# One-hot loop of an expert routing: places by one tensor op on VectorE, rows split over three engines

**Profiler page.** How to read it: one execution, slowest core, us unless ns; L and a number is a source line. 1 busy time by engine, 2 the same in 40 slices (tenths; PEclk the granted TensorE clock), 3 DMA queues, 4 the chain that set the end, 5 groups by cost and what they waited for, 6 DMA issues and landing times. The chain is left out here.

```text
span 1605.4 us, 35777 instructions
## 1 busy us (share of the span) xinstructions
PE 1293.8 (81%) x9368; PEld 1127.5 (70%) x9369; DVE 1028.7 (64%) x2892; ACT 866.9 (54%) x2779; POOL 935.7 (58%) x973
## 2 busy tenths in 40 slices
PE   5724999999999936888888766824999999999936
PEld 4712999999999825455555445812999999999925
DVE  4698444444444478699999997697444444444478
ACT  4645556555565555544444324745555555555555
POOL 4301677677767521798888655401677767767521
PEclk8855999999999957899999997955999999999967
DMA  7510111111111162000000000300111111111165
GB/s 179 179 51 10 44 45 45 45 45 46 44 42 48 37 164 55 1 2 0 0 0 0 1 1 20 86 1 9 43 47 45 45 45 45 46 42 48 37 161 164
DMA packets 83287, 78.88 MB, mean 49 GB/s; under 512 B 11425, under 2 KB 72481, under 8 KB 82849
## 3 DMA queue, kind: packets, MB, share of 16 engines
q1 hardware_dynamic: 65824, 42.04, 9.3%
q0 software_dynamic: 17408, 36.24, 7.8%
HBM read 47.28 MB, written 30.97 MB: 49 GB/s over the span
## 5 line engine op out<-in xcount | busy, mean ns | idle before, releaser
L1004 DVE TENSOR_TENSOR act_t<-silu,psum 128x512 f32<-128x512 f32 x272 | 187.0, 688 | 298.5 <-ACT silu L596 297.7
L738 POOL DMA_INDIRECT out_dram<-slot_out,scatter_now x272 | 270.0, 993 | 163.9 <-DVE slot_out L1009 77.7
L731 POOL DMA_INDIRECT slot_h<-h_dram,gather_now x272 | 271.5, 998 | 87.4 <-issue 70.2
L406 PE MATMUL psum<-slot_ht,ln 128*128 128x128 f32 x2176 | 300.1, 281 | 10.0 <-DVE ln L999 3.6
L409 PE MATMUL psum<-slot_ht,ln_t 128*128 128x128 f32 x2176 | 289.2, 276 | 0.0
L417 PE MATMUL psum<-w_down,act_t 128*128 x2176 | 287.6, 275 | 1.2 <-DVE act_t L1004 1.2
L406 PEld LDWEIGHTS psum<-slot_ht,ln 128*128 128x128 f32 x2176 | 266.6, 193 | 26.2 <-DVE ln L999 26.0
L409 PEld LDWEIGHTS psum<-slot_ht,ln_t 128*128 128x128 f32 x2176 | 266.7, 193 | 0.0
L417 PEld LDWEIGHTS psum<-w_down,act_t 128*128 128x128 f32 x2176 | 264.8, 192 | 1.6 <-issue 1.6
L596 ACT ACTIVATE silu<-psum 128x512 f32<-128x512 f32 x272 | 161.8, 595 | 171.7 <-PE psum L409 171.7
L999 DVE COPY ln<-w_gate 128x512 f32 x272 | 115.4, 425 | 129.4 <-PE psum L409 125.5
(11 more groups left out here) (182 smaller groups left out, 2178.2 us busy)
## 6 DMA issues: line engine op xcount, KB each, us to landing
wide<-out_dram SPq DMA_DIRECT2D x64, 264.0 KB, 3.2
h_dram<-h SPq DMA_DIRECT2D x32, 256.0 KB, 2.3
slot_h<-h_dram,gather_now POOLq DMA_INDIRECT x272, 2.5
out_dram<-slot_out,scatter_now POOLq DMA_INDIRECT x272, 2.3
out_x<-x SPq DMA_DIRECT2D x16, 256.0 KB, 3.0
w_gate<-in_wg SPq DMA_DIRECT2D x1, 2048.0 KB, 7.8
w_up<-in_wu SPq DMA_DIRECT2D x1, 2048.0 KB, 12.3
w_down<-in_wd SPq DMA_DIRECT2D x1, 2048.0 KB, 16.7
```

Source lines behind the costliest of these rows:

```text
L406: pe.matmul(psum[:, 1 + u % 2, c * P:(c + 1) * P], gate_now[:, u % 2, c * P:(c + 1) * P], slot_ht[:, u % 2, :], start=True, stop=True)
L731: pool.indirect_dma_start(out=slot_h[:, u % 4, :], out_offset=None, in_=h_dram[:, :], in_offset=bass.IndirectOffsetOnAxis(ap=gather_now[:, ...
L738: pool.indirect_dma_start(out=out_dram[:, :], out_offset=bass.IndirectOffsetOnAxis(ap=scatter_now[:, u:u + 1], axis=0), in_=slot_out[:, u ...
L1004: dve.tensor_tensor(act_t[:, u % 2, :], silu[:, u % 2, :], psum[:, 3 + u % 2, :], ALU.mult).then_inc(act_done, 1)
```

**Old kernel.**

| what | value |
|---|---|
| median of 3 runs | 1607.11 us (1606.3 to 1613.33) |
| the profiled execution | 1607.2 us, span 1605.4 us |
| loop of layer one, first DVE operation to DVE's first read of the sums | 99.50 to 140.03 us |
| loop of layer two, first DVE operation | 1065.18 us |
| granted TensorE clock, 99.5 to 161.5 us | 0.52 |
| DVE, place of one column (L950), 128x128 f16 | 192 times, mean 252 ns |
| DVE, row of one column (L951), 128x136 f16 | 192 times, mean 314 ns |
| busy over the span | PE 81%, DVE 64%, Pool 58%, ACT 54% |

**Computes.**

```python
def _L0_ffn_ref(s, ...):                      # 8192 tokens of 128, E = 8 experts, TOP_K = 2
    h = rmsnorm(x @ W_in.T, in_norm_w)
    logits = h @ Wr.T
    _, idx = jax.lax.top_k(logits + expert_bias, TOP_K)
    g_topk = jax.nn.softmax(jnp.take_along_axis(logits, idx, axis=-1), axis=-1)
    ...
    for e in range(8):                        # the kernel computes only the chosen experts
        oe = rmsnorm(silu(h @ Wg[e].T) * (h @ Wu[e].T) @ Wd[e].T, enorm_w[e])
        out = out + gates[:, e:e + 1] * oe
    return rmsnorm(out, out_norm_w) @ W_out.T

x = x + 0.5 * _L0_ffn_ref(_layernorm(x), ...)
x = x + _L0_attn_ref(_layernorm(x), ...)
x = x + 0.5 * _L0_ffn_ref(_layernorm(x), ...)
```

**Change tried.** One DVE tensor op compares the iota with the places of four columns at once, for which the places are first copied to f16 (`slots_half`, once in each layer). DVE keeps the scaled row of column 0, Pool makes those of columns 1 and 2, ACT that of column 3. ACT makes no places any more. TensorE waits for a further semaphore, `pool_rows`, ahead of each quad.

```diff
 # TensorE
                     pe.wait_ge(hot_ready, layer * PAIR_QUADS + j + 1)
+                    pe.wait_ge(pool_rows, layer * PAIR_QUADS + j + 1)
 # ScalarE
-                    if u == 1:
-                        act_e.activation(place_distance[:, :], iota_half[:, 0:P], ACT.Abs, scale=-1.0, bias=slots[:, pair:pair + 1])
...
-                    if u == 1:
-                        act_e.activation(hot_place[:, 4 * u + 3, :], place_distance[:, :], ACT.Relu, scale=-1.0, bias=ones[:, 0:1])
 # GpSimd
+                def hot_rows(j):
+                    u = j % 2
+                    wait(pool, hot_used, layer * PAIR_QUADS + j - 1)
+                    for k in (1, 2):
+                        pair = 4 * j + k
+                        last = pool.tensor_scalar(hot_row[:, 4 * u + k, :], iota_half[:, :], tiles[:, pair:pair + 1],
+                                                  row_here[:, pair:pair + 1], ALU.is_equal, ALU.mult)
+                    last.then_inc(pool_rows, 1)
+                pool.wait_ge(route_pe, 2 * layer + 2)
+                turns(PAIR_QUADS, [(0, hot_rows)])
 # VectorE
+                then(dve.tensor_copy(slots_half[:, :], pair_place[:, :, :].rearrange("p w t -> p (w t)")))
                 def one_hots(j):
...
-                    if u == 0:
-                        dve.tensor_scalar(hot_place[:, 4 * u + 3, :], iota_half[:, 0:P], slots[:, 4 * j + 3:4 * j + 4], None, ALU.is_equal)
-                    for k in range(3):
-                        pair = 4 * j + k
-                        dve.tensor_scalar(hot_place[:, 4 * u + k, :], iota_half[:, 0:P], slots[:, pair:pair + 1], None, ALU.is_equal)
-                        last = dve.tensor_scalar(hot_row[:, 4 * u + k, :], iota_half[:, :], tiles[:, pair:pair + 1],
-                                                 row_here[:, pair:pair + 1], ALU.is_equal, ALU.mult)
-                    last.then_inc(hot_ready, 1)
+                    dve.tensor_tensor(hot_place[:, 4 * u:4 * u + 4, :], iota_half[:, 0:P].unsqueeze(1).broadcast_to([P, 4, P]),
+                                      slots_half[:, pair:pair + 4].unsqueeze(2).broadcast_to([P, 4, P]), ALU.is_equal)
+                    dve.tensor_scalar(hot_row[:, 4 * u, :], iota_half[:, :], tiles[:, pair:pair + 1],
+                                      row_here[:, pair:pair + 1], ALU.is_equal, ALU.mult).then_inc(hot_ready, 1)
```

More of the change, by code:

```diff
@@ L155, in build @@
         hot_place, hot_row = sb("hot_place", [P, 8, P], F16), sb("hot_row", [P, 8, SLOT_TILES], F16)
-        tile_distance, place_distance = sb("tile_distance", [P, 2, SLOT_TILES], F16), sb("place_distance", [P, P], F16)
+        tile_distance, slots_half = sb("tile_distance", [P, 2, SLOT_TILES], F16), sb("slots_half", [P, TOP * TILES], F16)
         row_here, less_row = sb("row_here", [P, TOP * TILES]), sb("less_row", [P, TOP * TILES])
@@ L224, in build @@
         hot_ready, hot_used, distance_ready = sem("hot_ready"), sem("hot_used"), sem("distance_ready")
-        act_rows, centred, first_scaled = sem("act_rows"), sem("centred"), sem("first_scaled")
+        act_rows, pool_rows, centred, first_scaled = sem("act_rows"), sem("pool_rows"), sem("centred"), sem("first_scaled")
         gathered = [sem(f"gathered{k}") for k in range(4)]
@@ L547, in ffn @@
                 tiles = pair_tile[:, :, :].rearrange("p w t -> p (w t)")
-                slots = pair_place[:, :, :].rearrange("p w t -> p (w t)")
                 def last_of_quad(j):
@@ L708, in ffn @@
                 end_stage(pool, stage)
+                tiles = pair_tile[:, :, :].rearrange("p w t -> p (w t)")
+                def hot_rows(j):
[8 more added lines that the diff above has]
+                turns(PAIR_QUADS, [(0, hot_rows)])
                 end_stage(pool, stage + 1)
@@ L938, in ffn @@
                 dve.memset(row_of[:, :], -1.0).then_inc(route_pe, 1)
-                slots = pair_place[:, :, :].rearrange("p w t -> p (w t)")
                 tiles = pair_tile[:, :, :].rearrange("p w t -> p (w t)")
+                then(dve.tensor_copy(slots_half[:, :], pair_place[:, :, :].rearrange("p w t -> p (w t)")))
                 def one_hots(j):
-                    u = j % 2
+                    u, pair = j % 2, 4 * j
                     wait(dve, hot_used, layer * PAIR_QUADS + j - 1)
-                    if u == 0:
-                        dve.tensor_scalar(hot_place[:, 4 * u + 3, :], iota_half[:, 0:P], slots[:, 4 * j + 3:4 * j + 4], None, ALU.is_equal)
-                    for k in range(3):
-                        pair = 4 * j + k
-                        dve.tensor_scalar(hot_place[:, 4 * u + k, :], iota_half[:, 0:P], slots[:, pair:pair + 1], None, ALU.is_equal)
-                        last = dve.tensor_scalar(hot_row[:, 4 * u + k, :], iota_half[:, :], tiles[:, pair:pair + 1],
-                                                 row_here[:, pair:pair + 1], ALU.is_equal, ALU.mult)
-                    last.then_inc(hot_ready, 1)
+                    dve.tensor_tensor(hot_place[:, 4 * u:4 * u + 4, :], iota_half[:, 0:P].unsqueeze(1).broadcast_to([P, 4, P]),
+                                      slots_half[:, pair:pair + 4].unsqueeze(2).broadcast_to([P, 4, P]), ALU.is_equal)
+                    dve.tensor_scalar(hot_row[:, 4 * u, :], iota_half[:, :], tiles[:, pair:pair + 1],
+                                      row_here[:, pair:pair + 1], ALU.is_equal, ALU.mult).then_inc(hot_ready, 1)
                 turns(PAIR_QUADS, [(0, one_hots)])
```

**Estimate beforehand.** The prediction took VectorE to bound the loop at 1.245 us a quad; 2 x 0.40 + 0.55 + 0.05 makes 1.40 us, 10 us more over 64 quads, plus under 1 us for copying places: sum 1617, forecast 1616 us, range 1586 to 1644.

**Outcome.** New time over old: 1.0377, so slower.

The changed kernel takes 1669.12 us (median of 4 runs, 1667.42 to 1672.0), the kernel before 1610.2 us over the runs beside it (1606.3 to 1613.33). The ratio is 1.0377, 95% interval 1.0351 to 1.0404: slower by 3.8%.

What follows compares the result with a forecast made beforehand.

Steps and rivals of the forecast that it cites:

- The loop is bound by VectorE and lies on the path: Routing loops: VectorE runs without a gap, 1.245 us a quad, about 80 us for 64 quads, and the expert stage waits.
- DVE and ACT alone would need under 1 us: Changed loop, per quad: DVE's tensor op 0.69 us plus row 0.31 us, under 1 us; ACT 0.89 us.
- Pool and DVE get in each other's way: Changed loop: DVE's tensor op and Pool's operations run one after the other, adding 0.55 us a quad.
- A Pool row costs 0.40 us: Changed loop: each of Pool's two rows a quad takes 0.40 us, estimated from a 459 ns two-input Pool row.
- The other two terms: Changed loop, per quad besides Pool's two rows: 0.55 us for the overlap with DVE and 0.05 us for DVE's row.
- The way to the other side: Loop: short Pool operations slip in beside DVE, ACT paces at 0.89 us, 23 us return, 1584 us; faster by over 0.5%: 0.32.

**Why the prediction was wrong.**

**The main cause.** The loop now runs at the pace of Pool, at 2.11 us a quad instead of 1.245, and the two loops take 54.8 us longer together, of 61.6 us between the profiled spans. The loss has two parts. With DVE's tensor op reading its iota from PSUM, and all else the same, Pool's row cost 813 ns and the loops took 51.78 us each instead of 67.95 (the kernel 1633.52 us): so 32.3 us of the 54.8 come from Pool and DVE excluding each other. The other 22.5 us are Pool's own price, two rows of 0.81 us in a quad where all of DVE's work had taken 1.245 us.

**The loop is bound by VectorE and lies on the path: right.** Its change of 54.8 us came through to the end.

**DVE and ACT alone would need under 1 us: borne out.** In the changed kernel DVE's tensor op took 0.70 us and its row 0.36 us, and DVE sat idle for 1.12 us in each quad. With the tensor op kept and all three rows on DVE the loops took 41.69 us against 40.53 before: the tensor op is no loss to speak of.

**Pool and DVE get in each other's way: right, with the victim exchanged.** The prediction read off the mix stage that a DVE op with two SBUF inputs waits for Pool, and put 0.55 us a quad on it. In the loop Pool's row was the one that grew, from 0.81 to 1.32 us, 0.51 us a quad; with one row on Pool it grew by 0.33 us only. In the mix stage DVE's op had started 0.11 us after Pool's; in the loop it started 0.01 us after Pool's row, and that row was held up. Whether the lead is what decides was not tested. The Trainium skill, page "SBUF — State Buffer", section "Who interferes with whom", says that a DVE instruction with two SBUF inputs contends with a Pool instruction that reads SBUF, and one with at most one SBUF input, outside the modes that use both ports, doesn't. This case's traces agree: with two SBUF inputs Pool's rows took 1060 ns on the mean, with one of the two in PSUM 813 ns, and 812 ns with DVE idle.

**A Pool row costs 0.40 us: the step that failed.** It was estimated from Pool's f32 multiply of two tensors, 459 ns for 128x128, less something for the missing second input. Run by itself the row op took 812 ns, and a two-tensor multiply of the same 136 columns 416 ns. Count of inputs is the wrong measure: the scalar op has two arithmetic operations and two pointer scalars, and its price was 355 ns plus 3.4 ns a column, while constants in place of the pointer scalars saved 0.14 us and one operation with one pointer scalar 0.18 us. Two rows at 0.41 us too little are 0.82 us a quad. The other two terms were a little too high, 0.51 us instead of 0.55 for the overlap and nothing instead of 0.05 for DVE's row, which runs beside Pool's. So a quad came out 0.71 us longer than forecast, 2.11 instead of 1.40 us, which is 45 us over 64 quads, of the 53 us between the 1616 us forecast and the 1669.12 us measured. The rest lies mainly outside the loops, on which the forecast put nothing. The Trainium skill, page "GPSIMD Engine Reference", section "4.1 Engine selection", calls Pool's one-input work roughly line-rate; here a Pool copy of 136 columns took 303 ns, but the scalar op 812 ns where DVE did the same row in 0.31 us, so for this op the measurement differs, and it decides.

**The way to the other side**, in which Pool's operations slip in beside DVE and ACT sets the pace at 0.89 us, needed short Pool operations and fell with the same step (its 1584 us also lay just below the stated range, which began at 1586). With one row on Pool the loops did get shorter, 36.91 us, and the kernel took 1606.35 us, 0.9997 of the time before (0.9983 to 1.0011): an attention of 347.7 instead of 343.0 us took most of the gain of 7.2 us.

**What lies outside the loops.** 6.8 us of the span's difference lie outside the loops, 4.3 us of them in the attention, whose code did not change: it took 343.0 us twice in the kernel before and 347.3 and 347.5 us in the changed one. There too Pool and DVE exclude each other. A DVE division with two SBUF inputs takes 0.28 us when it starts 0.05 us ahead of a long Pool operation and 2.28 us when it starts 0.05 us after it; twelve divisions were held up for that long in the changed kernel and ten in the kernel before, and the longer turns account for the 4.3 us. In the kernel before, the granted clock was 1.2 GHz for 3.4 us just where the two others went through, and in the changed kernel it was 2.4 GHz there. Whether that is the reason was not tested; why the clock differed there and where the remaining 2.5 us come from stay open.

**What to carry to other kernels.**

Before work is moved to Pool, price the very operation, with its scalars and its count of arithmetic steps: a price taken from another kind of Pool operation was off by a factor of two, and a scalar op cost twice a two-tensor multiply of the same width. Then add what the neighbour on DVE costs it: a DVE op with two SBUF inputs beside Pool's reads lengthened Pool's work (1060 ns a row), and an input moved to PSUM took that away (813 ns). Where an engine gets a share of each turn, give it no more than the present pace: one 1.14 us row of Pool fitted into a quad of 1.245 us, two did not. A faster loop need not show in the kernel's time: with one row on Pool the loops were 7.2 us shorter and the kernel took 0.9997 of the time before.

**What the runs showed of the hardware.**

Pool's price depended on the form of the operation, and for the row op not on element type: for 128x136 a copy took 303 ns, an f32 multiply of two tensors 416 ns, a compare with one pointer scalar 628 ns, compare and multiply 668 ns with constants and, with two pointer scalars, 812 ns in f16 and 817 ns in f32. Which of Pool and DVE waited went with a tenth of a microsecond in their starts. In the attention, DVE's division takes 0.28 us in some turns and 2.28 us in others, in one and the same execution, as the kernel before's timeline shows: in the first pair DVE starts 0.05 us ahead of Pool, in the second 0.05 us after it, and it ends 0.16 us after Pool. In the routing loop a DVE op that started 0.01 us after Pool's row took its usual 0.70 us, and Pool's row took 1.32 us instead of 0.81.

```profile
879.79 0.28 DVE L1137 TENSOR_TENSOR att<-intra,recip_den 128x128 f32<-128x128 f32 x1
879.84 2.26 POOL L763 TENSOR_TENSOR kv<-phi,v_one 128x1152 f32<-128x1152 f32 x1 [0.45 <-DVE phi L1094]
...
920.68 2.17 POOL L763 TENSOR_TENSOR kv<-phi,v_one 128x1152 f32<-128x1152 f32 x1 [0.36 <-DVE phi L1094]
920.73 2.28 DVE L1137 TENSOR_TENSOR att<-intra,recip_den 128x128 f32<-128x128 f32 x1
```
